# Moving the first transposes of y into the next batch's step 0, the k transposes in front of a tile, and the projection behind the last tile, in an attention and mixture-of-experts kernel

## The chip, the cores and the metric

The kernel runs on one core of a Trainium2 chip. The metric is the device time of one execution in microseconds (us); lower is better.

## The reference

The input x has 16 batches of 512 positions and 128 features. What is computed is this, with xn the row-normalised x:

```python
xn = _layernorm(x, axis=-1)
x = x + attention(xn, w_q, w_k, w_v, w_o) + ffn(xn, Wr, br, W1, b1, W2, b2, gamma, beta)

def attention(x, ...):
    q, k, v = x @ w_q, x @ w_k, x @ w_v       # 16 heads of q, 4 of k and v, 8 wide
    q, k = rope(rms_norm(q)), rope(rms_norm(k))
    scores = tanh(q k^T / sqrt(8) / 50) * 50  # causal mask
    return (softmax(scores) @ v) @ w_o

def ffn(x, ...):                              # 8 experts, hidden width 512
    top 2 experts of each row by x @ Wr + br, weights by softmax of the two logits
    o = relu(x @ W1[e] + b1[e]) @ W2[e] + b2[e]
    return _layer_norm(x + weighted sum of the two o) * gamma + beta
```

## The kernel before

Each batch holds T = 4 row tiles of 128. The work has two streams that share all engines. The attention goes batch by batch in four steps (b, g), one for each group g of four heads, 64 steps in all. The experts' work goes over 149 "slots": a slot is a tile of 128 rows that were sorted to one expert.

In step (b, g) TensorE computes five blocks of scores (L700), ScalarE applies tanh to each (L626) and exp in two units (L634), GpSimd masks the diagonal blocks (L576), and TensorE multiplies by v for the group before (`pv`, L715). VectorE copies the finished pair of groups from PSUM to `y_raw` (L1054). `y_transpose` (TensorE, `four_transposes`, L723) puts a half of y back into rows, and `normalise_y` (VectorE, L1061 and L1064) divides by the softmax sums. There are two halves for each batch: half 0 from groups 0 and 1, half 1 from groups 2 and 3. Both are needed by `y_tok` (the transpose of y) and `out_proj` in step 2 of the next batch.

In the same four steps the next batch is prepared. Step 0: `normalise_x` (VectorE, L946), `x_transpose` (L723, copied out at L952) and the projection `qkv` in two halves (L755, copied out at L961 and L965). Step 1 and the start of step 2: `qk_rms` parts 0 to 4 on VectorE; part 0 is L972, L974 and L976 and needs both halves of the projection. Step 2: `split`, which lays out `q_rows` and `k_rows` (L1025, L1029). Step 3: the transposes of k (L766, copied at L1038) and of q in four tiles (L775, copied at L1044).

A slot on TensorE is the transpose of its input rows (L830), the second matmul of the slot four before it (L836) and the first matmul of the slot two before it (L848); on VectorE it is L1167, L1171 and L1175; on ScalarE it is the four relu instructions (L660); on GpSimd a scatter (L607); on SyncE the loads of rows and weights.

The order on every engine is written out by hand. `attention_step` gives, for a step, a list of parts with places called "slot"; `make_order` puts two to five slots at these places, spreads the router's parts (`stats`, `x_norm`, `router`, `top`, `count`, `total`, `rank`) over the step by position, and adds the scatters, the sums of the experts' rows (`sum`, L1181 to L1200) and `finish` (L1219, L1224) at the step's end. Each engine runs through that one list, in order, and does its own share of each part. So an engine never overtakes: an instruction that waits holds up all behind it.

Everything that TensorE hands over apart from scores, pv and the hidden layer goes through two PSUM banks, `ps_misc0` and `ps_misc1`, taken in turn. The list USE numbers these parts; part n waits until part n-2 was copied out:

```python
def fill(pe, part):
    n = USE[part]
    if n >= MISC_RING:
        pe.wait_ge(misc_free[n % MISC_RING], n // MISC_RING)
    return ps_misc[n % MISC_RING]
```

The first scores of a batch wait until its last q tile has been copied out (`kq_ready`, set behind L1044 by an instruction of L1049).

Of the kernel before, what the change touches and what calls it, by code (L numbers as in the profile page):

```python
# [99 lines left out]
def attention_step(b, g):  # L100

    def s(k):
        return ("scores", b, g, k)

    return ((("normalise_x", b + 1), s(0), s(1), "slot", s(2), "slot", ("exp", b, 0, 0), ("x_transpose", b + 1),
             ("pv", b - 1, 3, 0), s(3), "slot", s(4), ("pv", b - 1, 3, 1), "slot", ("exp", b, 0, 1), ("qkv", b + 1, 0),
             "slot", ("qkv", b + 1, 1),),
            (("qk_rms", b + 1, 0), s(0), ("y_transpose", b - 1, 1), s(1), ("qk_rms", b + 1, 1), "slot", s(2),
             ("qk_rms", b + 1, 2), s(3), "slot", "slot", ("qk_rms", b + 1, 3), ("exp", b, 1, 0), ("pv", b, 0, 0), s(4),
             "slot", ("exp", b, 1, 1), ("pv", b, 0, 1), ("qk_rms", b + 1, 4),),  # L110
            (("split", b + 1, 0), s(0), s(1), "slot", ("y_tok", b - 1), s(2), ("split", b + 1, 1), "slot",
             ("split", b + 1, 2), ("exp", b, 2, 0), s(3), "slot", ("pv", b, 1, 0), "slot", ("split", b + 1, 3), s(4),
             ("exp", b, 2, 1), ("out_proj", b - 1), ("pv", b, 1, 1), "slot",),
            (s(0), s(1), "slot", ("k_transpose", b + 1), ("exp", b, 3, 0), ("q_transpose", b + 1, 0), s(2), "slot", s(3),
             ("y_transpose", b, 0), ("pv", b, 2, 0), ("q_transpose", b + 1, 1), "slot", ("q_transpose", b + 1, 2), s(4),
             ("exp", b, 3, 1), ("q_transpose", b + 1, 3), ("pv", b, 2, 1), "slot",))[g]


def make_order():
# [3 lines left out]
    for n in range(STEPS + KV):  # L123
        b, g = n // KV, n % KV
        step = list(attention_step(b, g))

        want = 0
# [1182 lines left out]
```

## Time and profile before

| | us |
|---|---|
| median of 3 runs | 925.62 |
| lowest and highest run | 924.39, 929.29 |
| the profiled execution, its own time | 924.08 |
| its span, first to last instruction | 922.3 |

Busy in that span: TensorE 757.1 us, ScalarE 758.1, VectorE 707.1, GpSimd 471.4.

A row of the timeline is: start (us from the span's start), length in us, engine, line, operation, result <- operands with their shapes, and xN for N instructions merged. In brackets stands how long the engine had been idle before and what ended it. PE is TensorE, PEld its loading of weights, DVE is VectorE, ACT ScalarE, POOL GpSimd. DVEq is VectorE's sequencer.

### The profile page before, as it was taken

What the parts mean: (1) busy time and instruction counts of PE and PEld (TensorE: products, weight loads), DVE (VectorE), ACT (ScalarE), POOL (GpSimd) and SP (SyncE); (2) the same over time, 40 slices, a digit from 0 to 9 for tenths busy, and PEclk for the clock granted to TensorE, in tenths of its full rate; (3) what the DMA queues carried; (4) which work ended last, traced back from release to release, by engine and by line L of the source; (5) the groups of instructions that cost most, each with busy time, mean ns of one, the idle gap of its engine ahead of it and who ended that gap; (6) DMA issues with size and microseconds to landing.
All of it is one profiled execution on the core that took longest, in us unless ns stands there. A gap on an engine that the chain in (4) does not pass through costs nothing.

```text
span 922.3 us, 20705 instructions
## 1 busy us (share of the span) xinstructions
PE 757.1 (82%) x7024; PEld 523.0 (57%) x7024; DVE 707.1 (77%) x2067; ACT 758.1 (82%) x1068; POOL 471.4 (51%) x629
## 2 busy tenths in 40 slices
PE   2565689887878879998998999989999898885753
PEld 2422356665655557776676766667777666663221
DVE  6699978968467567777977789695867879879596
ACT  2297868869789769898897999989999888887890
POOL 1038842458888864443565657564543534434220
PEclk9558789999999989999999999999999999998795
DMA  6991143446556466555666757665766767650221
GB/s 169 352 305 55 41 124 90 130 113 181 137 164 173 133 187 177 154 162 158 184 196 189 211 162 224 200 192 171 205 194 194 216 179 225 181 162 10 60 78 46
DMA packets 110520, 149.51 MB, mean 162 GB/s; under 512 B 15744, under 2 KB 60928, under 8 KB 110416
## 3 DMA queue, kind: packets, MB, share of 16 engines
q1 hardware_dynamic: 101552, 129.95, 49.8%
q0 software_dynamic: 8864, 18.24, 5.6%
q8 instruction: 57, 0.93, 0.4%
q14 instruction: 47, 0.39, 0.1%
HBM read 115.68 MB, written 37.19 MB: 166 GB/s over the span
## 4 chain that ended last, share of the span: by engine, by line
PE 35%; DVE 29%; POOL 12%; ACT 12%; issue 7%; DMA 3%; SPq 2%; DVEq 0%
PE ps_y L715 7%; POOL rows_in L599 7%; PE ps_hid L848 7%; PE ps_misc L836 6%; ACT probs L626 5%; ACT probs L634 4%; PE ps_score L700 4%; POOL probs L576 3%; ACT hT L660 3%; PE ps_misc L723 3%; PE ps_misc L775 2%; POOL rows_out L607 2%; DVE xn_half L1219 2%; PE ps_misc L830 2%; DVE xn_half L1224 2%
## 5 line engine op out<-in xcount | busy, mean ns | idle before, releaser
L626 ACT ACTIVATE probs<-ps_score 128x1024 f32<-128x1024 f32 x320 | 324.1, 1061 | 57.1 <-PE ps_score L700 57.0
L576 POOL TENSOR_SCALAR_AFFINE_SELECT probs<-probs 128x512 f32<-128x512 f32 (+1 forms) x320 | 181.0, 590 | 247.1 <-ACT probs L634 246.5
L634 ACT ACTIVATE probs<-probs 128x2048 f32<-128x2048 f32 (+1 forms) x128 | 303.4, 2370 | 2.0
L660 ACT ACTIVATE hT<-ps_hid,w_t 128x128 f32<-128x128 f32 x596 | 173.9, 401 | 63.1 <-PE ps_hid L848 62.7
L607 POOL DMA_INDIRECT rows_out<-o_row,xs x149 | 153.1, 1027 | 125.8 <-DVE o_row L1175 102.3
L715 PE MATMUL ps_y<-probs,v_aug 128*32 128x512 f32 (+3 forms) x2048 | 182.4, 478 | 27.5 <-POOL probs L576 27.5
L848 PE MATMUL ps_hid<-xsT,w_t 128*128 128x128 f32 x1192 | 163.7, 282 | 11.1 <-DMA w_t<-w_b 8.4
L836 PE MATMUL ps_misc<-w_t,hT 128*128 128x128 f32 x1192 | 161.7, 280 | 3.6 <-DVE y_tok L1064 2.2
L848 PEld LDWEIGHTS ps_hid<-xsT,w_t 128*128 128x128 f32 x1192 | 150.0, 197 | 13.2 <-DMA w_t<-w_b 9.0
L836 PEld LDWEIGHTS ps_misc<-w_t,hT 128*128 128x128 f32 x1192 | 154.6, 201 | 4.9 <-DVE y_tok L1064 2.5
L700 PE MATMUL ps_score<-qT,kT 64*128 64x512 bf16 (+3 forms) x1024 | 118.8, 316 | 39.4 <-ACT probs L626 35.9
L599 POOL DMA_INDIRECT rows_in<-xn_half,slot_i x128 | 131.2, 1025 | 32.1 <-issue 30.4
L715 PEld LDWEIGHTS ps_y<-probs,v_aug 128*32 128x32 f32 x2048 | 56.1, 115 | 92.6 <-issue 43.4
L700 PEld LDWEIGHTS ps_score<-qT,kT 64*128 64x128 bf16 x1024 | 35.0, 96 | 125.7 <-ACT probs L626 64.5
L1167 DVE COPY xsT<-ps_misc 128x128 f32<-128x128 f32 x149 | 42.5, 285 | 77.3 <-PE ps_misc L836 75.4
L830 PE MATMUL ps_misc<-ident,xs 128*128 128x128 f32 x149 | 48.4, 325 | 13.8 <-DVE o_row L1171 5.4
L1044 DVE COPY qT<-ps_misc 128x1024 bf16<-128x1024 bf16 x64 | 43.5, 684 | 19.6 <-PE ps_misc L775 19.2
L1175 DVE TENSOR_TENSOR o_row<-o_row,xs 128x128 f32<-128x128 f32 x149 | 51.8, 348 | 5.1
L830 PEld LDWEIGHTS ps_misc<-ident,xs 128*128 128x128 f32 x149 | 20.9, 140 | 44.5 <-issue 25.5
L775 PEld LDWEIGHTS ps_misc<-ident_b,q_rows 128*128 128x128 bf16 x512 | 31.7, 101 | 22.0 <-issue 12.8
L775 PE MATMUL ps_misc<-ident_b,q_rows 128*128 128x128 bf16 x512 | 40.4, 226 | 4.1 <-DVE qT L1044 2.6
L1054 DVE COPY y_raw<-ps_y 128x512 f32<-128x512 f32 x32 | 22.0, 687 | 27.0 <-PE ps_y L715 26.6
(125 smaller groups left out, 868.1 us busy)
## 6 DMA issues: line engine op xcount, KB each, us to landing
w_t<-w_b SPq DMA_DIRECT2D x149, 320.0 KB
w_t<-w_b SPq DMA_DIRECT2D x149, 258.0 KB, 3.1
rows_in<-w_t SPq DMA_DIRECT2D x38, 258.0 KB, 4.3
xs<-rows_in SPq DMA_DIRECT2D x149, 64.5 KB, 2.9
space<-rows_out SPq DMA_DIRECT2D x16, 512.0 KB, 4.5
x_res<-in_x SPq DMA_DIRECT2D x16, 256.0 KB, 3.9
out<-xn_half SPq DMA_DIRECT2D x16, 256.0 KB, 2.5
rows_out<-o_row,xs POOLq DMA_INDIRECT x149
```

The costliest lines, as they stand in the source:

```text
L576: nc.gpsimd.affine_select(out=part, in_=part, compare_op=ALU.is_ge, fill=0.0, base=0, pattern=[[0, n] for n in part.shape[1:-1]] + [[1, P] ...
L599: pool.indirect_dma_start(rows_in[h], bass.IndirectOffsetOnAxis(ap=slot_i[:, j, t:t + 1], axis=0), xn_half[:, t % XT, :], None).then_inc(s ...
L607: pool.indirect_dma_start(rows_out[tile_part(m)], bass.IndirectOffsetOnAxis(ap=xs[m % X_RING][:, D:DW].bitcast(i32), axis=0), o_row[m % O_ ...
L626: nc.scalar.activation(probs[g % 2][:, k * SLOT:(k + 1) * SLOT], ps_score[(SLOTS * g + k) % 2][:, :], ACT.Tanh, scale=1.0 / (CAP * HD ** 0 ...
L634: nc.scalar.activation(v, v, ACT.Exp, scale=CAP).then_inc(exp_done, 1)
L660: last = nc.scalar.activation(hT[m % T_RING][:, c * P:(c + 1) * P], ps_hid[:, c * P:(c + 1) * P], ACT.Relu, bias=w1_t[m % W_RING][:, F + c ...
L700: last = nc.tensor.matmul(dst[:, at:at + cols], kT[par][rows, g % 2, i * P:(i + 1) * P], qT[par][rows, head // 2, i * P:SEQ], start=(at % ...
L715: last = nc.tensor.matmul(ps_y[32 * h:32 * h + 32, i * P:SEQ], v_aug[b % 2][:, i, g % 2, h % 2, :], probs[g % 2][:, at:at + SEQ - P * i], ...
L775: last = nc.tensor.transpose(bank[:, j * P:(j + 1) * P], q_rows[:, t, 2 * j:2 * j + 2, :, :].rearrange("p h r d -> p (h r d)"), ident_b[:, :])
L830: last = nc.tensor.transpose(bank[:, 0:P], xs[s % X_RING][:, 0:D], ident[:, :])
L836: last = nc.tensor.matmul(bank[:, P:2 * P], hT[m % T_RING][:, c * P:(c + 1) * P], w2_t[m % W_RING][:, c * P:(c + 1) * P], start=(c == 0 an ...
L848: last = nc.tensor.matmul(ps_hid[:, c * P:(c + 1) * P], w1_t[m % W_RING][:, c * P:(c + 1) * P], xsT[m % T_RING][:, :], start=(c == 0), sto ...
```

## The change

Only the table in `attention_step` changes. No instruction is added or taken away; three things move, and one more with them:

1. `y_transpose` of half 0 leaves step 3 of its own batch and stands in step 0 of the next batch, behind the second block of scores.
2. `k_transpose` stands in front of the first slot of step 3, not behind it.
3. Both halves of `qkv` stand behind the last slot of step 0 (the second half first). Before, the first half stood in front of it.
4. `qk_rms` part 0 stands in step 1 behind the second block of scores, so behind `y_transpose` of half 1. Before, it stood at the step's head.

```diff
-    return ((("normalise_x", b + 1), s(0), s(1), "slot", s(2), "slot", ("exp", b, 0, 0), ("x_transpose", b + 1),
-             ("pv", b - 1, 3, 0), s(3), "slot", s(4), ("pv", b - 1, 3, 1), "slot", ("exp", b, 0, 1), ("qkv", b + 1, 0),
-             "slot", ("qkv", b + 1, 1),),
-            (("qk_rms", b + 1, 0), s(0), ("y_transpose", b - 1, 1), s(1), ("qk_rms", b + 1, 1), "slot", s(2),
+    return ((("normalise_x", b + 1), s(0), s(1), ("y_transpose", b - 1, 0), "slot", s(2), "slot", ("exp", b, 0, 0),
+             ("x_transpose", b + 1), ("pv", b - 1, 3, 0), s(3), "slot", s(4), ("pv", b - 1, 3, 1), "slot", ("exp", b, 0, 1),
+             "slot", ("qkv", b + 1, 1), ("qkv", b + 1, 0),),
+            (s(0), ("y_transpose", b - 1, 1), s(1), ("qk_rms", b + 1, 0), ("qk_rms", b + 1, 1), "slot", s(2),
...
-            (s(0), s(1), "slot", ("k_transpose", b + 1), ("exp", b, 3, 0), ("q_transpose", b + 1, 0), s(2), "slot", s(3),
-             ("y_transpose", b, 0), ("pv", b, 2, 0), ("q_transpose", b + 1, 1), "slot", ("q_transpose", b + 1, 2), s(4),
-             ("exp", b, 3, 1), ("q_transpose", b + 1, 3), ("pv", b, 2, 1), "slot",))[g]
+            (s(0), s(1), ("k_transpose", b + 1), "slot", ("exp", b, 3, 0), ("q_transpose", b + 1, 0), s(2), "slot", s(3),
+             ("pv", b, 2, 0), ("q_transpose", b + 1, 1), "slot", ("q_transpose", b + 1, 2), s(4), ("exp", b, 3, 1),
+             ("q_transpose", b + 1, 3), ("pv", b, 2, 1), "slot",))[g]
```

VectorE, around the border of steps (10, 0) and (10, 1), before. L1167 to L1175 are a slot, L961 and L965 a half of the projection, L1219 and L1224 a `finish`, L972 to L976 `qk_rms` part 0, L1061 and L1064 `normalise_y` of half 1:

```order
L961 COPY qk<-ps_misc1 128x320
L965 COPY v_aug1<-ps_misc1 128x2x2x8 x2
L1167 COPY xsT0<-ps_misc0 128x128
...
L961 COPY qk<-ps_misc1 128x320
L965 COPY v_aug1<-ps_misc1 128x2x2x8 x2
L1219 SCALAR_TENSOR_TENSOR xn_half<-xn_half,space,gb 128x128 x4
L1224 SCALAR_TENSOR_TENSOR xn_half<-xn_half,space,x_res 128x128 x4
L972 TENSOR_TENSOR qk_a<-qk 128x640
L974 TENSOR_REDUCE ms<-qk_a 128x80
L976 TENSOR_SCALAR ms<-ms 128x80
L1061 RECIPROCAL den1<-ps_misc0 128x32
L1064 TENSOR_TENSOR y_tok<-ps_misc0,den1 128x4x64
```

And the same place with the change:

```order
L1167 COPY xsT0<-ps_misc1 128x128
...
L961 COPY qk<-ps_misc0 128x320
L965 COPY v_aug1<-ps_misc0 128x2x2x8 x2
L961 COPY qk<-ps_misc1 128x320
L965 COPY v_aug1<-ps_misc1 128x2x2x8 x2
L1219 SCALAR_TENSOR_TENSOR xn_half<-xn_half,space,gb 128x128 x4
L1224 SCALAR_TENSOR_TENSOR xn_half<-xn_half,space,x_res 128x128 x4
L1061 RECIPROCAL den1<-ps_misc0 128x32
L1064 TENSOR_TENSOR y_tok<-ps_misc0,den1 128x4x64
L972 TENSOR_TENSOR qk_a<-qk 128x640
L974 TENSOR_REDUCE ms<-qk_a 128x80
```

The slot is copied out ahead of both halves of the projection, and `ps_misc0` with half 1 of y is freed ahead of `qk_rms` part 0.

TensorE in step (13, 3), before. L700 are scores, L830, L836 and L848 a slot, L766 the k transposes, L775 a tile of q transposes, L723 the transposes of y's half 0, L715 `pv`:

```order
L700 MATMUL ps_score0<-qT1,kT1 128x384 x2
L830 MATMUL ps_misc1<-ident,xs8 128x128
L836 MATMUL ps_misc1<-w2_t3,hT1 128x128 x4
L848 MATMUL ps_hid<-xsT0,w1_t1 128x128 x4
L766 MATMUL ps_misc0<-ident_b,k_rows 128x128 x8
L775 MATMUL ps_misc1<-ident_b,q_rows 128x128 x8
L700 MATMUL ps_score1<-qT1,kT1 128x256 x4
L700 MATMUL ps_score0<-qT1,kT1 128x512 x2
L723 MATMUL ps_misc0<-ident,y_raw0 128x128 x4
L715 MATMUL ps_y<-probs0,v_aug1 32x512 x4
L775 MATMUL ps_misc1<-ident_b,q_rows 128x128 x8
L830 MATMUL ps_misc0<-ident,xs0 128x128
```

And with the change, from there to the start of step (14, 0):

```order
L766 MATMUL ps_misc1<-ident_b,k_rows 128x128 x8
L830 MATMUL ps_misc0<-ident,xs8 128x128
...
L715 MATMUL ps_y<-probs0,v_aug1 32x512 x4
L775 MATMUL ps_misc0<-ident_b,q_rows 128x128 x8
L830 MATMUL ps_misc1<-ident,xs0 128x128
...
L723 MATMUL ps_misc1<-ident,y_raw0 128x128 x4
L830 MATMUL ps_misc0<-ident,xs2 128x128
L836 MATMUL ps_misc0<-w2_t2,hT1 128x128 x4
L848 MATMUL ps_hid<-xsT0,w1_t0 128x128 x4
L700 MATMUL ps_score0<-qT0,kT0 128x256 x4
L723 MATMUL ps_misc1<-ident,xn 128x128 x4
```

In step 3 the slot behind a q tile now takes the bank of another q tile, where before it took the bank of y. In step 0 the transposes of x now take the bank of y.

## Rows read from the trace of the kernel before

**Rows 1.** The page: span, and busy time of each engine.
```profile
span 922.3 us, 20705 instructions
...
PE 757.1 (82%) x7024; PEld 523.0 (57%) x7024; DVE 707.1 (77%) x2067; ACT 758.1 (82%) x1068; POOL 471.4 (51%) x629
```
**Rows 2.** Busy us in stretches: PE, PEld, DVE, ACT, POOL, clock, DMA share, GB/s.
```profile
350.00:400.00 50.00, 49.20 (x482) 37.23 (x482) 38.03 (x106) 45.81 (x72) 21.82 (x31) 1.00 0.57 162
627.00:634.00 7.00, 7.00 (x82) 5.22 (x81) 4.10 (x9) 6.70 (x13) 3.77 (x5) 1.00 0.64 199
719.00:727.00 8.00, 5.55 (x33) 3.56 (x32) 7.86 (x17) 5.83 (x12) 4.10 (x6) 0.79 0.77 239
```
**Rows 3.** Waits from 350 to 850 us: us in total, times, longest.
```profile
ACT hT L660 <- PE ps_hid L848: 35.6, 35, 3.4
...
PE ps_misc L830 <- DVE y_tok L1064: 4.7, 3, 2.2
```
**Rows 4.** Timeline of step (10, 1), behind a finish.
```profile
601.58 0.81 DVE L972 TENSOR_TENSOR qk_a<-qk 128x640 f32<-128x640 f32 x1
...
603.40 0.35 DVE L1061 RECIPROCAL den<-ps_misc 128x32 f32<-128x32 f32 x1
603.78 0.42 DVE L1064 TENSOR_TENSOR y_tok<-ps_misc,den 128x256 f32<-128x256 f32 x1
...
604.26 0.33 PE L830 MATMUL ps_misc<-ident,xs 128*128 128x128 f32 x1 [2.10 <-DVE y_tok L1064]
606.42 1.14 ACT L660 ACTIVATE hT<-ps_hid,w_t 128x128 f32<-128x128 f32 x4 [1.80 <-PE ps_hid L848]
```
**Rows 5.** Timeline of batch 14, its steps 1 and 3.
```profile
824.30 1.55 PE L836 MATMUL ps_misc<-w_t,hT 128*128 128x128 f32 x8 [2.16 <-DVE y_tok L1064]
...
850.36 1.04 PE L766 MATMUL ps_misc<-ident_b,k_rows 128*128 128x128 bf16 x8 [6.09 <-DVE q_rows L1029]
```
**Rows 6.** Timeline of step (13, 3).
```profile
793.66 0.66 PE L723 MATMUL ps_misc<-ident,y_raw 128*128 128x128 f32 x4
...
796.90 0.38 DVE L1200 BATCH_NORM_AGGREGATE space<-stats 128x2 f32<-128x6 f32 x4
...
797.90 0.68 DVE L1044 COPY qT<-ps_misc 128x1024 bf16<-128x1024 bf16 x1
...
798.03 0.33 PE L830 MATMUL ps_misc<-ident,xs 128*128 128x128 f32 x1 [2.17 <-DVE y_tok L1064]
800.00 0.61 PE L775 MATMUL ps_misc<-ident_b,q_rows 128*128 128x128 bf16 x8
800.20 1.14 ACT L660 ACTIVATE hT<-ps_hid,w_t 128x128 f32<-128x128 f32 x4 [3.15 <-PE ps_hid L848]
```
**Rows 7.** Timeline of steps 3 of batches 2, 6, 9 and 12.
```profile
195.22 0.61 PE L700 MATMUL ps_score<-qT,kT 64*128 64x512 bf16 x6 [2.12 <-DVEq L1049]
...
419.32 0.62 PE L775 MATMUL ps_misc<-ident_b,q_rows 128*128 128x128 bf16 x8 [2.43 <-DVE qT L1044]
...
580.06 1.14 ACT L660 ACTIVATE hT<-ps_hid,w_t 128x128 f32<-128x128 f32 x4 [0.86 <-PE ps_hid L848]
...
740.27 0.33 PE L830 MATMUL ps_misc<-ident,xs 128*128 128x128 f32 x1 [0.43 <-DVE y_tok L1064]
...
742.43 1.14 ACT L660 ACTIVATE hT<-ps_hid,w_t 128x128 f32<-128x128 f32 x4 [2.40 <-PE ps_hid L848]
```
**Rows 8.** Waits over the whole span, TensorE for ScalarE's relu.
```profile
PE ps_hid L848 <- ACT hT L660: 2.4, 5, 0.6
```
**Rows 9.** Timeline of step (7, 0), the second half of the projection.
```profile
438.60 0.89 PE L755 MATMUL ps_misc<-w_qkv,xnT 128*128 128x192 f32 x4 [1.85 <-DVE v_aug L965]
```
**Rows 10.** Timeline of steps 0 of batches 10, 13 and 14.
```profile
589.16 0.66 PE L723 MATMUL ps_misc<-ident,xn 128*128 128x128 f32 x4 [1.43 <-DVE xn L946]
...
756.63 0.89 PE L755 MATMUL ps_misc<-w_qkv,xnT 128*128 128x192 f32 x4 [0.81 <-DVE xnT L952]
...
809.21 0.66 PE L723 MATMUL ps_misc<-ident,xn 128*128 128x128 f32 x4 [1.33 <-DVE xn L946]
```

## The prediction

> **What bounds the kernel now.** I read the page's busy times first. ScalarE and TensorE are both busy for 82% of the span and VectorE for 77% [rows 1]: no engine is full over the whole, so I asked for the stretches. From 350 to 400 us TensorE is busy for 49.20 of 50 us and ScalarE for 45.81 [rows 2]; so the two take turns in setting the pace, and a stall of TensorE turns into idle time of ScalarE soon after. The waits between 350 and 850 us say which way it goes: ScalarE waits 35.6 us in total for the first matmul of a slot [rows 3]. This is the stock that a better order can draw on. Who makes TensorE late? In the same stretch it waits 4.7 us, three times, for VectorE's normalisation of y [rows 3]. It is the ring of two banks: a slot wants the bank that y's transposes filled, and VectorE has other work ahead of emptying it. Outside that stretch I draw on a single wait, in batch 2.
>
> **The change, part by part.** Each gain is what I think ends at ScalarE or at the start of the next scores, not the whole wait.
>
> *A: part 0 of qk_rms behind y's half 1.* In step (10, 1) VectorE starts part 0 at 601.58 and reaches the y of half 1 only at 603.40, and ends it at 604.20. TensorE has waited 2.10 us for that bank when its slot starts at 604.26, and ScalarE waits 1.80 us for that slot's matmul [rows 4]. With the change the two y instructions run first, from about 601.6 to 602.4, and the bank is free 1.8 us earlier. VectorE's work up to the next slot's copy is the same, only in another order, so nothing behind is later. Gain: 1.8 us. In batch 14 the same wait is 2.16 us, but there TensorE waits 6.09 us two steps later for `q_rows` [rows 5], the end of VectorE's own chain, whose length does not change. What is gained in step 1 is lost in step 3: 0. Of the three waits of this kind between 350 and 850 us [rows 3] the other two stand in steps 3, under B.
>
> *B: y's half 0 leaves step 3.* In step (13, 3) VectorE does a `sum` (up to 797.28), then y (two instructions, 0.8 us), then the q tile; the slot waits 2.17 us for y's bank, the next q tile's transposes come at 800.00, and ScalarE has waited 3.15 us [rows 6]. With the change the slot's bank is free at once and VectorE copies the q tile right behind the sum, at 797.3 to 798.0. So the next transposes can start at 798.0 instead of 800.00: 2.0 us. Step (12, 3) shows 0.43 us of wait; with the 0.66 us of the transposes themselves [rows 6, 7] that is 1.1 us, and ScalarE has 2.40 us of idle time to take it from. In step (6, 3) TensorE waits 2.43 us for a q tile behind the router's `top`, which in turn follows y on VectorE: 0.8 us less work ahead of it, and I take 0.8. In step (9, 3) ScalarE waits 0.86 us; TensorE is freed of 0.66, so 0.7. In step (2, 3) TensorE waits 2.12 us for the last q tile's copy, at the end of VectorE's chain [rows 7]; with 0.8 us of work off that chain, 0.8. Sum of B: 2.0 + 1.1 + 0.8 + 0.7 + 0.8 = 5.4 us.
>
> In the other batches I take nothing. TensorE is busy without a gap over the border of steps 3 and 0 (7.00 of 7 us from 627 [rows 2]), so it only does the same 0.66 us later.
>
> *C: k transposes in front of the slot.* Five times TensorE waits for the relu of the slot before, 2.4 us in total, at most 0.6 [rows 8], mostly at this slot. The k transposes, 0.61 us long, would fill it. Bounds: 0, if ScalarE is no later anyway, and 2.4. I take half, 1.2, since ScalarE's own wait behind it is shorter.
>
> *D: the projection behind the last slot.* Nothing is waited for less. The wait of 1.85 us in step (7, 0) is for VectorE, which is still in the router's `rank` [rows 9]; the slot's copy would stand behind the same work, and the projection would wait for the slot's bank. TensorE does the same instructions up to the next scores. Bounds: 0.9 us either way, one half of the projection [rows 9]. I take 0. The cover is VectorE's idle time between the two halves; if it is gone, the copy of a half comes later by its 0.8 us.
>
> *E: y's half 0 arrives in step 0.* This is the price. VectorE gets 0.8 us more [rows 4] between `normalise_x` and the next slot's copy, and x's transposes now need the bank that y filled. In batches 10 and 14 TensorE already waits 1.43 and 1.33 us for `xn`, in batch 13 it waits 0.81 us for the copy of x's transposes [rows 10]. There the 0.8 us lie on the path: 3 x 0.8 = 2.4 us. In the rest VectorE has been idle shortly before: 0 beyond what B left out. If that cover is gone, 0.8 us for each of 15 batches.
>
> *The clock.* The transposes of y and of x now stand with a single slot between them. The rows show 1.00 for 627 to 634 us, where most of TensorE's work is transposes, and 0.79, between the levels 1.2 and 2.4 GHz, in 719 to 727 us, where it was busy for only 5.55 of 8 us [rows 2]. By these rows I take 0. The Trainium skill (TensorE: Matmul & The Clock Gate, "PE-mode transpose") says that transposes do not count as busy for the clock the way other matmuls do; that speaks against this change. By that rule the sum would lose its sign, as the last rival works out. The trace of 627 to 634 us, at 1.00, does not agree.
>
> **Sum.** 1.8 + 5.4 + 1.2 - 2.4 = 6.0 us. I add 0.5 us, an estimate without a row of its own, for the first two batches, whose step 3 loses the same 0.8 us of VectorE's work: 6.5 us. The profiled execution would go from 924.08 to 917.6 us. It was 1.5 us faster than the median of the runs; against the median, 925.62 - 6.5 = **919.1 us**.
>
> **The rivals.**
>
> *Given back.* VectorE's own work may set the end of more steps than batch 14's. What TensorE gains at one bank, it would wait for at the next. For it: batch 14 [rows 5], and 719 to 727 us, where VectorE is busy for 7.86 of 8 us. Against it: from 350 to 400 us it is busy for 38.03 of 50 [rows 2]. Then only B in batches 12 and 13 and half of C stay, 3.7 us, less 2.4: 924.3 us.
>
> *Slower: x's transposes wait for y's bank.* One mechanism: in step 0 VectorE empties y's bank only behind `normalise_x` and `finish`, TensorE has reached x's transposes, and all behind them (pv, the scores, the slots) are late by 0.8 us. B then gives nothing, since a TensorE that comes earlier out of step 3 only waits longer here; A and C keep 3.0 us. It decides from ten batches on: 10 x 0.8 = 8 us, above 3.0 us and the 4.6 us that can be told. In all 15 it is 12 - 3 = 9 us slower, 934.6 us. For it: three of the 16 batches wait at this place already [rows 10]. Against it: the others do not.
>
> *More than the parts.* Stalls of TensorE also delay slots, whose scatters and loads then come in bunches; ScalarE waits 35.6 us in the middle [rows 3], and I have drawn 6.5. If a quarter of the rest goes too, 7.3 us: 911.8 us.
>
> *The clock.* If y's and x's transposes with one slot between let the clock fall once in each of 14 batches, as from 719 to 727 us, then each fall costs 5.55 x (1 - 0.79) = 1.2 us of TensorE's work [rows 2], and 14 x 1.2 = 17 us are added to the forecast: 936 us. It is the case that the Trainium skill's page on TensorE, named above, would lead to.
>
> **How the numbers follow.** A measurement of this kernel can tell 0.5%, 4.6 us, from no change. The forecast of 919.1 us gets 0.54; it and "more than the parts" (0.08) are faster. "Given back" gets 0.24 and is no change. "Slower by x's transposes" gets 0.11 and the clock 0.03. Faster 0.62, same 0.24, slower 0.14. The range: below, it reaches to "more than the parts", with half of the bound of C and D (1.2 and 0.9 us) beneath it: 911. Above, it takes in "given back" with D's bound (0.9) and C at 0 (0.6), and about 1 us for what the medians of few runs differ by: 927. Left out are both slower cases (0.14) and a part of the best one.
>
> **What would show it.** In the changed kernel's profile: no wait for `y_tok` (L1064) in front of L830 at the place of 604 us, and ScalarE's wait of 1.80 us gone; L775 of batch 13 some 2 us earlier behind the `sum`; no waits of L848 on L660 in step 3. The wait for `q_rows` in batch 14 grows by about 2 us. L723 for `xn` in batches 10 and 14 waits for L1064 instead, 0.8 us later than `normalise_x` ends. I would be wrong if L723 waits for L1064 in most batches, if the waits of L830 move to another drain of the same length, or if the granted clock from 350 to 700 us is below 1.00.

## The result, and the profile after

The changed kernel took 924.34 us, the median of 22 runs (920.48 to 928.05); the kernel before, on the same chip, 928.23 us (22 runs, 924.19 to 934.51). The ratio is 0.9961, 95% interval 0.9946 to 0.9977: faster by 0.39%, 3.6 us (the two medians are 3.9 us apart), where the prediction gave 6.5 us, 0.70%. The direction came true and the size did not: the case that came is "within 0.5%", which had a chance of 0.24. 924.34 us lies inside the range and is the number of the rival "given back", but that it was met so closely is luck, as the parts show: the rival and the forecast say different things of each part, so the parts were tried one by one.

The page of the changed kernel answers to [rows 1]: the span and the busy time of each engine.
```profile
span 921.7 us, 20704 instructions
...
PE 753.6 (82%) x7023; PEld 526.4 (57%) x7024; DVE 705.1 (76%) x2067; ACT 759.5 (82%) x1068; POOL 472.7 (51%) x629
```
Its profiled execution took 923.47 us, the one of before 924.08 us. The two spans differ by 0.6 us only, though the medians of 22 runs differ by 3.9. The pair of profiles alone can therefore not show where the gain is; why, the experiments say below.

The stretches of [rows 2] in the changed kernel: busy us of PE, PEld, DVE, ACT, POOL, then granted clock, DMA share, GB/s.
```profile
350.00:400.00 50.00, 48.97 (x481) 36.21 (x480) 36.80 (x107) 45.84 (x72) 20.58 (x29) 1.00 0.57 165
627.00:634.00 7.00, 7.00 (x80) 5.39 (x79) 3.85 (x10) 7.00 (x13) 4.26 (x6) 1.00 0.78 225
719.00:727.00 8.00, 4.97 (x27) 3.90 (x27) 7.86 (x15) 5.78 (x11) 4.89 (x6) 0.63 0.72 217
```
From 627 to 634 us the clock is at 1.00, its upper level of 2.4 GHz, as before. From 719 to 727 us it is lower than before (0.63), again a stretch in which TensorE is not fed.

The waits from 350 to 850 us in the changed kernel, as in [rows 3]: total, times, longest.
```profile
ACT hT L660 <- PE ps_hid L848: 27.3, 30, 3.1
...
ACT probs L626 <- PE ps_score L700: 12.2, 10, 2.9
...
PE ps_misc L723 <- DVE y_tok L1064: 3.2, 2, 1.7
...
PE ps_misc L830 <- DVE y_tok L1064: 0.3, 1, 0.3
```
And one line of the same view of the kernel before, which the prediction did not use.
```profile
ACT probs L626 <- PE ps_score L700: 6.2, 5, 2.2
```
The waits of L830 for `y_tok` are gone (4.7 to 0.3 us) and ScalarE's waits for a slot fell from 35.6 to 27.3 us. But its waits for scores rose from 6.2 to 12.2: of 8.3 us, 6.0 came back at the next kind of instruction that ScalarE wants from TensorE. A second profile of the changed kernel (below) has 28.9 and 9.8 us, so the direction stands and the sizes are those of one execution. I had named one of the two lines as the stock to draw on; only both together say how long ScalarE waits for TensorE.

Step (10, 1) after, on the timeline, answers to [rows 4].
```profile
604.04 1.15 ACT L660 ACTIVATE hT<-ps_hid,w_t 128x128 f32<-128x128 f32 x4 [0.67 <-PE ps_hid L848]
...
604.84 0.33 PE L830 MATMUL ps_misc<-ident,xs 128*128 128x128 f32 x1 [0.30 <-DVE y_tok L1064]
```
The wait of 2.10 us is 0.30 and the step is 1.8 us shorter, as part A said.

Step (7, 0) after: VectorE, TensorE, ScalarE.
```profile
428.06 1.21 DVE L1120 CAST space<-ps_misc 32x1024 bf16<-32x1024 f32 x1
429.19 0.33 DVE L1061 RECIPROCAL den<-ps_misc 128x32 f32<-128x32 f32 x1
...
429.32 0.33 PE L830 MATMUL ps_misc<-ident,xs 128*128 128x128 f32 x1 [1.60 <-DVE space L1120]
...
431.48 1.15 ACT L660 ACTIVATE hT<-ps_hid,w_t 128x128 f32<-128x128 f32 x4 [2.06 <-PE ps_hid L848]
```
This is new and was not in the prediction. The ring has two banks. With one more user in step 0 (y), the slot no longer gets the bank that it got before, but the other, which holds the router's `count`. VectorE copies that bank (L1120) only behind `normalise_x`, until 429.27; the slot starts at 429.32. ScalarE waits 2.06 us, where before it waited for nothing, and the step is 2.2 us longer.

The same happens on a smaller scale in step (2, 0), where the bank holds another part of the router, copied out by L1090. TensorE and ScalarE in the changed kernel:
```profile
136.87 0.33 PE L830 MATMUL ps_misc<-ident,xs 128*128 128x128 f32 x1 [0.55 <-DVE space L1090]
...
138.13 1.14 ACT L660 ACTIVATE hT<-ps_hid,w_t 128x128 f32<-128x128 f32 x4 [0.64 <-PE ps_hid L848]
```
In the kernel before neither of the two waits there; the step is 0.7 us longer.

Step (2, 3): of the kernel before, TensorE, ScalarE and GpSimd's first scatter of the router's next part.
```profile
178.10 0.33 PE L830 MATMUL ps_misc<-ident,xs 128*128 128x128 f32 x1 [2.79 <-DVE x_res L1073]
178.27 1.06 PE L836 MATMUL ps_misc<-w_t,hT 128*128 128x128 f32 x8
...
180.26 1.14 ACT L660 ACTIVATE hT<-ps_hid,w_t 128x128 f32<-128x128 f32 x4 [2.27 <-PE ps_hid L848]
...
193.10 1.06 POOL L599 DMA_INDIRECT rows_in<-xn_half,slot_i  x1 [0.29 <-POOL xn_half L594]
```
The same of the changed kernel.
```profile
178.20 0.96 PE L766 MATMUL ps_misc<-ident_b,k_rows 128*128 128x128 bf16 x8 [2.88 <-DVE x_res L1073]
179.92 0.56 PE L802 MATMUL ps_misc<-ones_b,space 128*64 128x1 bf16 x8 [0.77 <-DVE o_row L1171]
180.76 0.47 PE L830 MATMUL ps_misc<-ident,xs 128*128 128x128 f32 x1 [0.28 <-DVE kT L1038]
181.02 1.91 PE L836 MATMUL ps_misc<-w_t,hT 128*128 128x128 f32 x8
...
184.68 1.14 ACT L660 ACTIVATE hT<-ps_hid,w_t 128x128 f32<-128x128 f32 x4 [6.55 <-PE ps_hid L848]
...
196.14 1.06 POOL L599 DMA_INDIRECT rows_in<-xn_half,slot_i  x1 [0.29 <-POOL xn_half L594]
```
Here TensorE waits for the residual's addition whatever comes first. Before, the slot came first, and ScalarE had its work 2.3 us later. Now the k transposes and the router's `count` stand in front of the slot: three waits before it starts, its eight matmuls (L836) take 1.91 instead of 1.06 us at a lower clock, and ScalarE waits 6.55 us. GpSimd's scatters begin 3.04 us later. The three waits and the late slot are a price of part C, which the prediction put at nothing. The lower clock is not C's doing: kernels without C have it at this place too, as the experiments show.

### The profile page after: what moved, and what is told of

Read it like the earlier page. It is cut to its first block, busy times and chain, and to the rows that moved or that the text cites. A ratio compares the mean times of both kernels' runs of the same rounds, so it can differ in the third digit from the quotient of the medians.

```text
span 921.7 us, 20704 instructions
## 1 busy us (share of the span) xinstructions
PE 753.6 (82%) x7023; PEld 526.4 (57%) x7024; DVE 705.1 (76%) x2067; ACT 759.5 (82%) x1068; POOL 472.7 (51%) x629
## 4 chain that ended last, share of the span: by engine, by line
PE 32%; DVE 24%; POOL 17%; ACT 15%; issue 7%; DMA 3%; SPq 2%; DVEq 0%; POOLq 0%
POOL rows_in L599 10%; PE ps_y L715 7%; ACT probs L626 6%; PE ps_hid L848 6%; PE ps_misc L836 6%; ACT probs L634 5%; POOL probs L576 4%; PE ps_score L700 3%; ACT hT L660 3%; POOL rows_out L607 3%; PE ps_misc L775 2%; PE ps_misc L723 2%; DVE xn_half L1219 2%; DVE xn_half L1224 2%; PE ps_misc L830 2%
## 5 line engine op out<-in xcount | busy, mean ns | idle before, releaser
L634 ACT ACTIVATE probs<-probs 128x2048 f32<-128x2048 f32 (+1 forms) x128 | 302.6, 2364 | 2.0
L715 PE MATMUL ps_y<-probs,v_aug 128*32 128x512 f32 (+3 forms) x2048 | 179.0, 471 | 28.0 <-POOL probs L576 28.0
L848 PE MATMUL ps_hid<-xsT,w_t 128*128 128x128 f32 x1192 | 164.9, 283 | 11.8 <-DMA w_t<-w_b 10.4
L836 PE MATMUL ps_misc<-w_t,hT 128*128 128x128 f32 x1192 | 163.4, 282 | 4.4 <-DVE o_row L1171 3.9
L848 PEld LDWEIGHTS ps_hid<-xsT,w_t 128*128 128x128 f32 x1192 | 151.2, 199 | 13.8 <-DMA w_t<-w_b 11.6
L836 PEld LDWEIGHTS ps_misc<-w_t,hT 128*128 128x128 f32 x1192 | 155.4, 202 | 5.8 <-DVE o_row L1171 4.4
L700 PE MATMUL ps_score<-qT,kT 64*128 64x512 bf16 (+3 forms) x1024 | 116.2, 310 | 44.8 <-ACT probs L626 41.3
L715 PEld LDWEIGHTS ps_y<-probs,v_aug 128*32 128x32 f32 x2048 | 56.1, 114 | 94.6 <-issue 45.7
L700 PEld LDWEIGHTS ps_score<-qT,kT 64*128 64x128 bf16 x1024 | 34.7, 95 | 127.4 <-ACT probs L626 67.8
L1167 DVE COPY xsT<-ps_misc 128x128 f32<-128x128 f32 x149 | 42.6, 286 | 65.0 <-PE ps_misc L836 62.8
L830 PE MATMUL ps_misc<-ident,xs 128*128 128x128 f32 x149 | 48.2, 323 | 11.0 <-DVE o_row L1171 6.8
L1175 DVE TENSOR_TENSOR o_row<-o_row,xs 128x128 f32<-128x128 f32 x149 | 51.6, 346 | 5.1
L775 PE MATMUL ps_misc<-ident_b,q_rows 128*128 128x128 bf16 x512 | 41.8, 231 | 5.6 <-DVE qT L1044 3.7
L775 PEld LDWEIGHTS ps_misc<-ident_b,q_rows 128*128 128x128 bf16 x512 | 33.2, 104 | 22.9 <-issue 13.7
L830 PEld LDWEIGHTS ps_misc<-ident,xs 128*128 128x128 f32 x149 | 21.0, 141 | 38.4 <-issue 23.1
```

Of the source, the lines that this page charges most:

```text
L634: nc.scalar.activation(v, v, ACT.Exp, scale=CAP).then_inc(exp_done, 1)
L700: last = nc.tensor.matmul(dst[:, at:at + cols], kT[par][rows, g % 2, i * P:(i + 1) * P], qT[par][rows, head // 2, i * P:SEQ], start=(at % ...
L715: last = nc.tensor.matmul(ps_y[32 * h:32 * h + 32, i * P:SEQ], v_aug[b % 2][:, i, g % 2, h % 2, :], probs[g % 2][:, at:at + SEQ - P * i], ...
L775: last = nc.tensor.transpose(bank[:, j * P:(j + 1) * P], q_rows[:, t, 2 * j:2 * j + 2, :, :].rearrange("p h r d -> p (h r d)"), ident_b[:, :])
L830: last = nc.tensor.transpose(bank[:, 0:P], xs[s % X_RING][:, 0:D], ident[:, :])
L836: last = nc.tensor.matmul(bank[:, P:2 * P], hT[m % T_RING][:, c * P:(c + 1) * P], w2_t[m % W_RING][:, c * P:(c + 1) * P], start=(c == 0 an ...
```

## The experiments

A job's kernels ran on one chip beside the kernel before (29 runs per job). "Step (b, g)" below is the time between the ends of ScalarE's last exponential (L634) of two neighbouring steps, so steps can be added.

**Each part alone, on the kernel before.** `s_rms` is A:
```diff
-            (("qk_rms", b + 1, 0), s(0), ("y_transpose", b - 1, 1), s(1), ("qk_rms", b + 1, 1), "slot", s(2),
+            (s(0), ("y_transpose", b - 1, 1), s(1), ("qk_rms", b + 1, 0), ("qk_rms", b + 1, 1), "slot", s(2),
```


> The kernel before, with only part 0 of qk_rms moved behind y's half 1 in step 1. My theory (each move acts where a wait stood or is made): step (0,1) 2.0 us shorter, since the router's count is copied out ahead of part 0, and step (10,1) 1.9 us shorter, no other step longer by over 0.3; in all 2 to 4 us faster (0.2 to 0.4%). The rival (the order only shifts waits, VectorE sets the end): both steps shorter, but given back within the next two batches, and no change in the time.

Measured: 0.9993 [0.9971, 1.0015], median 930.23 us. No gain in the time, though both steps are shorter as expected: (0, 1) by 2.0 us and (10, 1) by 1.8.

`s_y` is B, and with it E:
```diff
-    return ((("normalise_x", b + 1), s(0), s(1), "slot", s(2), "slot", ("exp", b, 0, 0), ("x_transpose", b + 1),
+    return ((("normalise_x", b + 1), s(0), s(1), ("y_transpose", b - 1, 0), "slot", s(2), "slot", ("exp", b, 0, 0), ("x_transpose", b + 1),
...
-             ("y_transpose", b, 0), ("pv", b, 2, 0), ("q_transpose", b + 1, 1), "slot", ("q_transpose", b + 1, 2), s(4),
+             ("pv", b, 2, 0), ("q_transpose", b + 1, 1), "slot", ("q_transpose", b + 1, 2), s(4),
```


> The kernel before, with only y's half 0 moved from step 3 into the next step 0. My theory: steps (6,3), (12,3) and (13,3) 1 to 1.5 us shorter each, step (7,0) 2 us longer, because the slot there now wants the bank of the router's count that VectorE empties behind normalise_x, and steps (10,0) and (14,0) 0.4 to 1 us longer, because x's transposes wait for y's bank; the sum 0 to 2 us faster, 0.1%. The rival that it is simply less work in step 3: 5 us faster.

Measured, over 6 runs: 0.9924 [0.9895, 0.9954], median 921.78 us: more than the whole change. The steps came as the theory has them, and its sum of 0 to 2 us did not.

`s_k` is C:
```diff
-            (s(0), s(1), "slot", ("k_transpose", b + 1), ("exp", b, 3, 0), ("q_transpose", b + 1, 0), s(2), "slot", s(3),
+            (s(0), s(1), ("k_transpose", b + 1), "slot", ("exp", b, 3, 0), ("q_transpose", b + 1, 0), s(2), "slot", s(3),
```


> The kernel before, with only the k transposes moved in front of the first slot of step 3. My theory: 0.4 us shorter in steps 3 of batches 5, 7, 8, 10 and 11, where the slot's first matmul waited for the relu; in step (2,3), where count, total and rank stand, 2 to 3 us longer, and GpSimd's scatters start later by as much; the sum about 0 to 1 us slower. The rival (the 3 us of step (2,3) come from another move): step (2,3) unchanged and 1.5 to 2 us faster in all.

Measured: 1.0024 [1.0002, 1.0045], median 930.59 us: a small loss. Steps 3 of batches 5, 7, 10 and 11 are 0.4 us shorter, that of batch 8 is not. Step (2, 3) is 19.7 us long, 2.5 more than in the first profile of before, but only 1.0 more than in its second.

`s_qkv` is D:
```diff
-             ("pv", b - 1, 3, 0), s(3), "slot", s(4), ("pv", b - 1, 3, 1), "slot", ("exp", b, 0, 1), ("qkv", b + 1, 0),
-             "slot", ("qkv", b + 1, 1),),
+             ("pv", b - 1, 3, 0), s(3), "slot", s(4), ("pv", b - 1, 3, 1), "slot", ("exp", b, 0, 1),
+             "slot", ("qkv", b + 1, 1), ("qkv", b + 1, 0),),
```


> The kernel before, with only the projection moved behind the last slot of step 0. My theory: the half that stood between two slots covered the wait of L848 for the relu of the slot before, since there is one bank for the hidden layer; without it L848 waits for L660 at the end of step 0, and steps 1 of batches 9, 11, 12 and 13 are 0.4 to 0.5 us longer, 2 to 3 us in all (0.2 to 0.3% slower). The rival (what I forecast): no step changes by over 0.2 us and the time stays.

Measured: 0.9975 [0.9954, 0.9996], median 927.43 us. Its rows show the small cost in (11, 1) and (12, 1) that the theory names, but the time is not 2 to 3 us longer.

**Parts taken out, and the same kernel twice.** `a_nok` is the changed kernel with C undone, `a_noqkv` the one with D undone (the diffs above, reversed), `y_qkv` is B and D on the kernel before, and `before_again` is the kernel before without an edit.

> The changed kernel with the k transposes back behind the first slot of step 3. By the times of the single moves (y's half 0 -0.8%, qkv -0.25%, qk_rms 0, k +0.25%) they add up: 0.6 to 1.0% faster than before, that is faster than the changed kernel. The rival (the moves do not add; the k transposes only fill a wait): as fast as the changed kernel, 0.4%, with steps 3 of batches 7, 10 and 11 0.4 us longer again.

> The changed kernel with the first half of the projection back in front of the last slot. Theory one (the trace: L848 waits for the relu at the end of step 0 in the changed kernel): steps (11,1) and (12,1) 0.5 us shorter and the whole 0.1 to 0.3% faster than the changed kernel. Theory two (the time of the single move: the projection behind the slot is a gain of 0.25%): 0.1 to 0.3% slower than the changed kernel, so 0.1 to 0.3% faster than before.

> The kernel before with y's half 0 and the projection moved, and neither qk_rms nor the k transposes. If the single moves add, 0.8 to 1.2% faster than before, the best so far. If qk_rms part 0 is what makes room for y's half 1 (the two steps that it shortens), it is 0.3 to 0.5% slower than the changed kernel without the k move.

> The kernel before once more, unchanged, for a second profile. Theory one (the profile shown was a fast execution, and several steps take a short or a long course by chance): the span is 3 to 7 us longer, and steps (2,3), (3,2), (9,1) or (13,3) are 1 to 3 us longer, as in the kernels that moved one part. Theory two (those steps are longer because of the moves): no step differs by over 0.5 us.

Measured: `a_nok` 0.9928 [0.9904, 0.9952], within the sum of the single moves; `a_noqkv` 0.9943 [0.9916, 0.9971], which does not tell its two theories apart, though (11, 1) and (12, 1) are 0.5 us shorter again; `y_qkv` 0.9938 [0.9916, 0.9961], less than the sum of its two. The second profile of the unchanged kernel has a span of 932.2 us against 922.3: 9.9 us apart with the same instructions. The profile that the prediction was made from is near the fast end of what this kernel does (its execution 924.08 us; the medians of before in the four jobs are 928.23, 929.58, 930.11 and 928.99).

**The new wait of (7, 0), and more combinations.** `y_not6` is B with batch 6's half 0 left where it was:
```diff
-    return ((("normalise_x", b + 1), s(0), s(1), ("y_transpose", b - 1, 0), "slot", s(2), "slot", ("exp", b, 0, 0), ("x_transpose", b + 1),
+    return ((("normalise_x", b + 1), s(0), s(1), *([("y_transpose", b - 1, 0)] if b != 7 else []), "slot", s(2), "slot", ("exp", b, 0, 0), ("x_transpose", b + 1),
...
-             ("pv", b, 2, 0), ("q_transpose", b + 1, 1), "slot", ("q_transpose", b + 1, 2), s(4),
+             *([("y_transpose", b, 0)] if b == 6 else []), ("pv", b, 2, 0), ("q_transpose", b + 1, 1), "slot", ("q_transpose", b + 1, 2), s(4),
```


> The kernel before with part B alone (y's half 0 in the next batch's step 0), except for batch 6, whose half 0 stays in step 3. B alone gave 0.9924 [0.9895, 0.9954]. Theory (step (7, 0) costs because y takes the bank of the router's `count`, whose copy stands behind normalise_x): step (7, 0) is back at its length before, 2.1 us shorter than with B alone, ScalarE's wait of 2.06 us there is gone, and step (6, 3) is 1.2 us longer; net 1 us shorter, ratio 0.991 (0.989 to 0.994). Rival (VectorE's own work sets that step, so the 2.1 us come back in step (7, 1)): ratio 0.992 to 0.994, with steps (6, 3) to (7, 2) together as long as with B alone. Rival (the stall is what lets TensorE's clock fall behind it): more than 3 us shorter, 0.989 or less.

`ab` is A and B, `ab_not6` is A and `y_not6`, `after_again` is the changed kernel without an edit.

> The kernel before with parts A and B, without C and D. If the parts add up as they came out singly (A 0.9993, B 0.9924): 0.992 (0.989 to 0.995). Theory (A shortens (10, 1) by 1.9 us, (0, 1) and (14, 1) by 2 and gives those two back): those three steps are shorter by 1.9 to 2.1 us against B alone, (14, 2) longer by 1.5 or more. Rival (A's gain is real and was hidden in its own run by chance falls of the clock): ratio 0.990 or less, 2 us below B alone. Rival (C and D make no difference beside A and B): the ratio is that of the whole change, 0.996 [0.9946, 0.9977].

> Parts A and B with batch 6's half 0 kept in step 3, without C and D: every edit that the profiles show as a gain, none that they show as a cost. If all of that counts, 0.5% to 0.9% faster than before, 0.991 to 0.995 if chance falls of the clock weigh more than the edits, and 0.990 or less if the 2 us of (10, 1) and of (7, 0) both reach the end. By steps: (10, 1) shorter by 1.9, (7, 0) as before, (12, 3) and (13, 3) shorter by 1.1 to 1.4 us.

> The changed kernel, profiled a second time. Its first profile has a span of 921.7 us and the same kernel before has had spans of 922.3 and 932.2. If the falls of the granted clock behind TensorE's waits are chance, this span differs from 921.7 by several us (920 to 932), all of the difference stands in stretches where one of the two has a lower clock, and the order's own effects are the same in both: (7, 0) 2.1 us longer than before, (10, 1) 1.9 shorter, (12, 3) and (13, 3) 1.1 to 1.4 shorter, (2, 3) 2 or more longer. If the spread of the two profiles of before is something of its own, this span is within 2 us of 921.7.

Measured: `y_not6` 0.9934 [0.9907, 0.9960]; `ab` 0.9949 [0.9919, 0.9978], so A's gain was not only hidden by chance in its own run; `ab_not6` 0.9939 [0.9912, 0.9967]. `after_again` has a span of 922.9 us, 1.2 from its first profile: the chance differences of 10 us that the first theory in its expectation asked for did not show in this pair, though the changed kernel's 22 runs still lie 7.6 us apart.

In `y_not6` the slot of step (7, 0) starts without a wait, and so does ScalarE:
```profile
430.83 0.33 PE L830 MATMUL ps_misc<-ident,xs 128*128 128x128 f32 x1
...
433.09 1.23 ACT L660 ACTIVATE hT<-ps_hid,w_t 128x128 f32<-128x128 f32 x4
```
The step is back at 12.7 us, and nothing of it comes back later in (7, 1) or (7, 2): the cause of that wait is shown. The 1.2 us that step (6, 3) had gained are lost again, so the net is some 1 us, too small for these ratios (0.9934 against 0.9924).

In `ab_not6` step (7, 0) did not go back to 12.7 us, as had been expected; it takes 14.3. The wait for `count` is gone there too, but the clock fell in step (6, 3) before it, and TensorE comes late into (7, 0) (see below).

**All runs together.** Eleven edited kernels with A, B, C and D on or off, and the kernel before in four jobs, make 245 runs. A least-squares fit of one number per part and one level per job, under the assumption that parts add up (and with batch 6's exception taken as nothing), gives, in us with 95% bounds:
```text
part                      forecast      fitted
A  qk_rms behind y            -1.8   -0.0 +- 1.0
B  y's half 0 moved (and E)   -3.5   -5.9 +- 1.1
C  k transposes first         -1.2   +2.2 +- 1.1
D  projection last             0.0   -0.6 +- 1.0
sum                           -6.5   -4.3
```
(B's forecast is 5.4 of gain, 2.4 of price, 0.5 for the first batches.) The sum agrees with the 3.9 us between the medians. So the total missed by a few us only because two misses, on A and C, were by luck partly covered by a third, on B.

The lengths of some steps, in us, in all 14 profiles:
```text
                parts  (0,1)  (2,0)  (2,3)  (6,3)  (7,0)  (9,1) (10,1) (12,3)  (13,2)..(14,2)
before          -       11.4   12.8   17.2   15.0   12.7   15.2   15.9   16.6    70.6
before_again    -       11.1   12.8   18.7   15.0   12.7   17.9   17.5   16.7    70.6
s_rms           A        9.4   12.8   19.3   15.6   14.9   17.9   14.1   16.7    74.3
s_k             C       11.1   12.8   19.7   15.5   13.4   14.1   15.9   16.5    70.7
s_qkv           D       11.4   12.8   18.5   15.0   12.7   18.0   15.9   16.7    71.1
s_y             B       11.1   13.5   18.6   13.8   14.9   15.5   15.9   15.6    68.4
y_not6          B       11.4   13.5   18.5   15.0   12.7   15.5   15.9   15.6    68.4
y_qkv           BD      11.4   13.5   18.5   13.8   14.9   15.3   15.9   15.6    68.0
ab              AB       9.4   13.5   18.6   13.8   14.9   14.9   14.1   15.6    68.6
ab_not6         AB       9.4   13.5   18.6   15.0   14.3   14.9   14.1   15.6    68.5
a_nok           ABD      9.4   13.5   18.5   13.8   14.9   15.0   14.0   15.6    69.0
a_noqkv         ABC      9.4   13.5   20.2   13.7   14.9   15.3   14.1   15.4    72.9
after           ABCD     9.4   13.5   20.2   13.7   14.9   15.7   14.0   15.4    69.2
after_again     ABCD     9.4   13.5   20.2   13.7   14.9   15.5   14.0   15.4    70.0
```
A difference that goes with a letter in every profile is taken as the order's doing; one that comes and goes in kernels with the same letter is the execution's. The two do not have to be guessed apart from one pair of profiles.

**Where the chance part comes from.** In `before_again` step (10, 1) is 1.6 us longer than in the first profile of the same kernel, behind the very wait of [rows 4]. TensorE in `before_again`:
```profile
612.67 0.43 PE L830 MATMUL ps_misc<-ident,xs 128*128 128x128 f32 x1 [2.11 <-DVE y_tok L1064]
612.89 1.92 PE L836 MATMUL ps_misc<-w_t,hT 128*128 128x128 f32 x8
```
and in the first profile of before:
```profile
604.26 0.33 PE L830 MATMUL ps_misc<-ident,xs 128*128 128x128 f32 x1 [2.10 <-DVE y_tok L1064]
604.42 1.06 PE L836 MATMUL ps_misc<-w_t,hT 128*128 128x128 f32 x8
```
The wait is the same to 0.01 us, and the eight matmuls behind it take 1.92 us in one execution and 1.06 in the other: the clock fell in one and not in the other. The stretch around it in `before_again` has a granted clock of 0.66:
```profile
612.00:617.00 5.00, 4.33 (x25) 3.72 (x25) 4.59 (x20) 1.57 (x5) 0.99 (x1) 0.66 0.42 106
```
It fell at this wait in one of the seven profiles that have it (all those without A). Behind the wait of 2.8 us in step (2, 3) matmuls took longer than at full clock in 13 of 14 profiles, and the one that was spared is the profile that the prediction was made from; that is 1.3 us of (2, 3) in the table, 17.2 against 18.5. In step (6, 3) of the seven kernels in which batch 6's half 0 of y is not moved, TensorE waits 2.43 or 2.44 us for a q tile, and the clock fell behind that wait in three of them. In `s_rms` and `ab_not6` the 24 matmuls of L715 behind it took 2.79 us, where they took 1.50 in the kernel before, and most of that shows in the next step: (7, 0) is 14.9 and 14.3 us long, without any wait for `count`.

The second source is an expert's weights. In step (9, 1) TensorE waits for their load, at L836 or at L848, in `before_again`:
```profile
557.77 1.76 PE L836 MATMUL ps_misc<-w_t,hT 128*128 128x128 f32 x8 [1.97 <-DMA w_t<-w_b]
```
in `s_qkv`:
```profile
553.86 1.16 PE L836 MATMUL ps_misc<-w_t,hT 128*128 128x128 f32 x8 [2.38 <-DMA w_t<-w_b]
```
and in the changed kernel:
```profile
554.04 1.16 PE L848 MATMUL ps_hid<-xsT,w_t 128*128 128x128 f32 x8 [1.45 <-DMA w_t<-w_b]
```
Without B the longest such wait is 1.97 to 2.38 us in three of five profiles, and step (9, 1) then 17.9 to 18.0 us; with B it is at most 1.45 in nine of nine, and the step at most 15.7.

## Why the prediction was wrong in size

The step that failed is above all C: its cost in (2, 3) was put at nothing, and a gain of 1.2 us was counted where the fit has a loss of 2.2. The two other terms that were off are A (1.8 us counted, 0.0 +- 1.0 fitted) and B with its price E (3.5 counted, 5.9 +- 1.1 fitted).

*A, qk_rms behind y: the step is right, its worth is not.* The 1.8 us of (10, 1) came in all seven profiles with A (14.1 or 14.0 against 15.9). So did a gain that the prediction did not count, 2.0 us in (0, 1), where TensorE waits for the router's `count` (2.72 us before, 0.98 in `s_rms`). In batch 14, where the prediction expected the gain to come and to be lost again, step (14, 1) is 2.1 us shorter. In the first profile of the changed kernel the wait for `q_rows` is
```profile
850.80 1.04 PE L766 MATMUL ps_misc<-ident_b,k_rows 128*128 128x128 bf16 x8 [3.37 <-DVE q_rows L1029]
```
instead of 6.09 us, where I had said that it would grow by 2 us; but in the second profile of the same kernel it is 6.94 us. So this sign of the prediction is not decided by one profile. Over (13, 2) to (14, 2) A gives nothing (`s_y` 68.4, `ab` 68.6), and in two of its profiles, `s_rms` and `a_noqkv`, that stretch is 74.3 and 72.9 us long.

The fit gives A 0.0 +- 1.0, with 3.8 us of gain in (0, 1) and (10, 1). A part of it is given back in (2, 1) and (2, 2), which together are 0.5 to 0.7 us longer in all seven profiles with A and in no other. Another trace of it is ScalarE's wait for scores from 350 to 850 us: 9.8 to 13.0 us in the seven profiles with A, 6.1 to 7.6 in six of the seven without. That A's earlier slots are paid for with later scores is a reading of these sums and not shown; what took the rest is open.

*B, y's half 0 out of step 3: right where it was looked for, and undersized as a whole.* Forecast 2.0 in (13, 3), 1.1 in (12, 3), 0.8 in (6, 3), 0.7 in (9, 3), 0.8 in (2, 3). Measured: -1.3 in the changed kernel's (13, 3), -1.2 in (12, 3), -1.3 in (6, 3), -0.4 in (9, 3), and no gain in (2, 3). The mechanism of (13, 3) is as described, on VectorE, TensorE and ScalarE after:
```profile
798.74 0.38 DVE L1200 BATCH_NORM_AGGREGATE space<-stats 128x2 f32<-128x6 f32 x4
798.75 1.15 ACT L660 ACTIVATE hT<-ps_hid,w_t 128x128 f32<-128x128 f32 x4 [0.65 <-PE ps_hid L848]
799.03 0.66 DVE L1044 COPY qT<-ps_misc 128x1024 bf16<-128x1024 bf16 x1
...
799.75 0.62 PE L775 MATMUL ps_misc<-ident_b,q_rows 128*128 128x128 bf16 x8 [1.03 <-DVE qT L1044]
```
The q tile's copy stands right behind the sum, and ScalarE waits 0.65 instead of 3.15 us. Four more steps 3 (batches 5, 7, 10, 11), in which I took nothing from B, are 0.4 us shorter each in nearly every kernel with B. That TensorE, busy without a gap, "only does the same 0.66 us later" was wrong there: what it does later lies behind scores that ScalarE wanted first. But the steps do not explain the fitted 5.9 us. In `s_y`, against the first profile of before, the gains named here (with (8, 3) and with (13, 2) to (14, 2) as a whole) make 6.4 us, and the prices in step 0 and (13, 1) of the next paragraph 5.1: 1.3 us are left. Step (9, 1) is 15.3 us in the mean of the nine profiles with B and 16.6 in the five without, which would be 1.3 us more; that B makes the weights' wait short is seen in these profiles and not shown by an edit. Some 3 us of what B is worth stand in no step that goes with the letter, and their cause is open.

*E, the price in step 0: right, and two items short.* L723 of x waits for `y_tok` where forecast, after:
```profile
591.63 0.63 PE L723 MATMUL ps_misc<-ident,xn 128*128 128x128 f32 x4 [1.51 <-DVE y_tok L1064]
...
809.79 0.63 PE L723 MATMUL ps_misc<-ident,xn 128*128 128x128 f32 x4 [1.72 <-DVE y_tok L1064]
```
It costs 0.5 us in (10, 0), 1.1 in (14, 0) and 0.7 over (13, 0) and (13, 1), 2.2 against 2.4 forecast. The items left out are (7, 0), 2.2 us, and (2, 0), 0.7 us in all nine profiles with B. I had read the ring's order for y, x and the slot and not for the router's parts. Step (7, 0) is the largest single miss among the steps, and `y_not6` shows it. With B and without C, (6, 0) costs 0.7 us more: the slot waits 0.24 us there for L952 in `s_y`.

*C, k transposes in front of the slot: wrong sign.* The forecast was a gain of 1.2 us from waits of at most 0.6 for the relu. The gain is there in s_k (0.4 in four steps), but B gives the same 0.4 in the same steps: it was one stock, and I drew on it twice. (C also takes away the 0.7 us that B costs in (6, 0), which the prediction had not counted.) The price was left out. In (2, 3) the k transposes, moved ahead of a slot, wait there for VectorE, and the slot behind them is late: 20.2 us in all three profiles with B and C, 18.5 to 18.6 in the six with B and without C. These 1.6 us are shown; the rest of the fitted 2.2 +- 1.1 is not located. `a_nok` shows this place with the slot first again, at the low clock too:
```profile
177.93 0.48 PE L830 MATMUL ps_misc<-ident,xs 128*128 128x128 f32 x1 [2.79 <-DVE x_res L1073]
178.19 1.92 PE L836 MATMUL ps_misc<-w_t,hT 128*128 128x128 f32 x8
...
181.58 1.14 ACT L660 ACTIVATE hT<-ps_hid,w_t 128x128 f32<-128x128 f32 x4 [3.76 <-PE ps_hid L848]
```
ScalarE waits 3.76 us, not 6.55, and the clock is not what tells the two apart. I had said that outside 350 to 850 us I draw on a single wait, in batch 2; I had not asked what the change does there.

*D, the projection behind the last slot: right as far as can be told.* Forecast 0, fitted -0.6 +- 1.0. The rows show a small cost that the prediction did not name, in (11, 1) and (12, 1): 0.5 us each in all five profiles with D, at most 0.1 in the others, and 0.3 us in (6, 1). In the two profiles with D and without A, (14, 1) is 1.2 us shorter. TensorE and ScalarE around the border of (11, 0) and (11, 1) after:
```profile
650.00 1.13 PE L848 MATMUL ps_hid<-xsT,w_t 128*128 128x128 f32 x8 [0.32 <-ACT hT L660]
...
655.74 1.14 ACT L660 ACTIVATE hT<-ps_hid,w_t 128x128 f32<-128x128 f32 x4 [0.38 <-PE ps_hid L848]
```
The half of the projection that stood between two slots had covered the wait for the relu; without it L848 waits. It is C's supposed gain, in reverse.

*The clock.* Forecast 0 for y's and x's transposes near each other. That held in the steps 0 of batches 4 to 14: from y's transposes to x's the clock is at 1.00 in both profiles of the changed kernel. In (11, 0) y's start at 638.2 us and x's at 643.1 (columns as in [rows 2], the clock is the third from the end):
```profile
635.00:640.00 5.00, 5.00 (x57) 4.22 (x48) 3.08 (x10) 4.97 (x8) 1.70 (x4) 1.00 0.80 236
640.00:645.00 5.00, 5.00 (x46) 3.41 (x44) 2.13 (x7) 4.60 (x11) 2.80 (x3) 1.00 0.50 146
```
So the 936 us of the rival did not come. The stretch from 627 to 634 us, on which the prediction rested this, was misread: it holds no transposes of x, and by the starts of its instructions 3.0 of its 7 us are transposes, not most of it. The Trainium skill (TensorE: Matmul & The Clock Gate, "PE-mode transpose") says that transposes do not count as busy for the clock as other matmuls do. Whether they do is not tested here, for in all these stretches most of TensorE's work is other matmuls. But it was a mistake to take the clock out of the sum. A wait of TensorE of 2 to 3 us costs its length and, where the clock falls behind it, more: 1.92 - 1.06 = 0.86 us for eight matmuls.

*The range and the reference.* I put the difference against a median of three runs, 925.62 us. With 109 runs the kernel before stands at 928 to 930. "Given back" meant 1.3 us less than that median by its 924.3; the same number is 3.9 us less than the median of before that was run beside it. That the measured time agrees with that rival is luck.

## What to carry to other kernels

Before a user is added to a ring of buffers or moved in it, list every user of that ring around each place, the rare ones too (here the router's): whose bank each one gets changes from there on, and the wait that appears is for the drain of somebody not in the diff. What is moved in front of work that another engine waits for brings its own wait along: ask at each place whether its input is there, and not only how long it takes. When gains are added up, see that two parts do not draw on one wait; a small factorial set of kernels (parts on and off, fitted together) sized four parts of 1 to 6 us each, where a single ratio could only tell 2 or 3 us. Of the kernels run here, those with B and without C (0.9924 to 0.9949) lie ahead of the full change (0.9961), by 2.2 +- 1.1 us of the fit; single pairs of them overlap, and which is best is within the noise.

## What was not expected of the hardware

The same instructions gave spans of 922.3 and 932.2 us. Part of it is TensorE's clock: behind waits equal to 0.01 us, eight matmuls took 1.06 us in one execution and 1.92 in another, so whether the clock falls at one and the same place differs between executions: behind the wait of 2.1 us in (10, 1) it fell in one profile of seven, behind the one of 2.4 us in (6, 3) in three of seven, and behind the one of 2.8 us in (2, 3) in 13 of 14. Part of it is one expert's weights, which came 0 to 2.4 us after TensorE wanted them at the same place of the program. The same kernel's wait for `q_rows` in batch 14 was 3.37 us in one profile and 6.94 in another. A profile of one execution shows one draw of all this: a step that is 1 or 2 us shorter in one profile against one profile is no evidence before it has been seen again.
